# Second attention of a two-layer AdaLN kernel: the causal mask on the diagonal block, as a product on TensorE or as a select on GpSimd

## Chip, cores and metric

One Trainium2 chip, all 8 cores, one launch. Two neighbouring cores take the same batch of 1024 tokens; there are four batches. The metric is device time in microseconds (us) of the slowest core. PE is TensorE, DVE VectorE, ACT ScalarE, POOL GpSimd, SP the queue that issues the DMAs.

## What is computed

Two layers with modulation by a condition vector: a state-space layer, a first attention with experts (causal, 8 heads), a second attention (causal, 16 heads of width 64), and a block with attention and experts. Only the second attention is touched:

```python
Q = jnp.einsum('bmd,hdk->bhmk', x, P_q)
Kt = jnp.einsum('bmd,hdk->bhmk', x, P_k)
Vt = jnp.einsum('bmd,hdv->bhmv', x, P_v)
logits = jnp.einsum('bhmk,bhnk->bhmn', Q, Kt) * scale
causal = jnp.tril(jnp.ones((m, m), dtype=bool))
logits = jnp.where(causal[None, None], logits, -jnp.inf)
weights = jax.nn.softmax(logits, axis=-1)
o = jnp.einsum('bhmn,bhnv->bhmv', weights, Vt)
y = jnp.einsum('bhmv,hdv->bmd', o, P_o)
```

## The kernel before

The stages follow each other on every engine: state space (`scan_*`), first attention (`att_*(.., True)`), second attention (`att_*(.., False)`, `moe` false), `ffn_*`, `moe_*`. Each engine has its own program in order; the engines meet by semaphores whose steps have names (`S.s_act.upto("e5", r)` waits until step e5 of round r is done).

The second attention has 8 rounds of two heads (h = 0, 1) over 1024 tokens in 8 blocks of 128. Scores are computed with the key block on the partitions. For key block j and head h (u = 2j + h, 16 slots a round, called s0 to s15) PE forms the products of K block j with all queries from block j on: `KA` with `QA` (L1493) and `KB` with `QB` (L1494), both in FP32 parts, in one or two PSUM banks of 512 columns. 8 rows of KB and QB carry the negative row maximum, so the scores come out with it subtracted. On the diagonal block, the first 128 columns of the tile, a bf16 product of `identb` with `mask_kq` (L1497) adds a large negative number above the diagonal. ACT takes the exponential of the tile from PSUM into `Pq` (L1666, steps e0 to e15; four buffers, so e(u) waits until the add of u - 4 is done, and for value product j - 2). POOL adds each exponential tile into `acc` (steps a0 to a15, L1747 for j = 0, L1751 after that); in the last round DVE does the odd ones (L1854, L1857). The sum of `acc` over the partitions is a PE product with ones (L1533), once a round, behind s1 of the next round. PE multiplies the values with `Pq` (steps p0 to p7, L1521): p(j) comes behind s(2j + 3), p7 at the end of the round. ACT copies the output (L1675), takes logarithm (L1646) and exponential of the sum (L1651), DVE multiplies (L1837).

The row maxima for a later round are computed between the slots. Their steps are named in a table of text, `SLOTS[False]`, one line for a slot, three parts divided by bars: ahead of the scores, behind the scores, behind the value product. `x0ij` is for head 0 the product of query block i with keys of half j (L1473, where it holds the diagonal a mask product L1476 follows) and its maximum on DVE (L1818); `qk0` the projection of q and k of head 0 (L644 to L646, three products each of 512 columns, two halves), which ACT copies (L1628, L1629) and DVE splits (L1802, L1805); `V0` the value projection of four token blocks (L1467; ACT copies it at L1633); `twice0` and `dup0` copies on ACT (L1637, L1640); `last0` the transposition of the maxima on PE (L1435), ahead of which DVE closes them with a maximum of four columns (M0, L1783) and behind which it writes QB's rows (R0, L1786). All work in the table is for the round that follows; `OPENING[False]` is the order of the same steps for round 0, ahead of the first slot. ACT works through a slot's steps behind e(u), POOL through add a(u) and, at u = 13 of rounds 0 to 5, the rest of the weights (L1599). The banks that the maxima take are given out in the order of the table.

The table's lines and the opening are written out by hand. `mask_kq` is made in the setup by a select on POOL (L2415); the first attention uses it too. The select of the setup on a 128x128 f32 tile is L2395. L533 is a POOL subtraction of the state-space stage.

Of the kernel before, what the change touches and what calls it, by code (L numbers as in the profile page):

```python
# [16 lines left out]
ALU = mybir.AluOpType  # L17
# [7 lines left out]
P = 128  # L25
NT = T // P
# [12 lines left out]
KR = HD + NT  # L39
# [68 lines left out]
def adaln_kernel(nc, A, out, parts_dram):  # L108
# [5 lines left out]
    with ctx:  # L114
# [4 lines left out]
        def steps(name, names, first=None):  # L119

            return Steps(ctx.enter_context(nc.semaphore(name)), names, first)
# [129 lines left out]
        V1 = cv.take(2, NT, 2, HD)  # L251
# [912 lines left out]
        def steps_of_slot(text):  # L1164

            def step(token):
# [25 lines left out]
                "V71 |  | last1",  # L1192
            ),
            False: (
                " | qk0 twice0 | ",
                " |  | V0",
                " | x030 | ",
                " | x040 x010 | x000",
                " | qk1 | ",
                " | twice1 | ",  # L1200
                " |  | dup0 x020",
                "x041 | x050 | ",
                "x170 x051 x060 |  | ",
                " | x061 x100 V1 x140 x120 x160 | x150",
                "x110 | x071 | ",
                " | x070 | x130 last0 x171",
                " |  | ",
                " | dup1 | x151",
                " |  | x141 x161",
                " |  | last1",  # L1210
            ),
        }
        OPENING = {
# [4 lines left out]
            ),  # L1218
            False: (
                "qk0 qk1 twice0 x040 x030 twice1 x020 x000 x130 V0 x140 x100 x051 x120 x110 x010 "  # L1220
                "V1 x050 x041 x070 x060 x150 x141 x160 dup0 x151 x071 x061 x171 dup1 x161 x170 "
                "last0 last1 "
            ),
        }
        PLAN = {moe: [steps_of_slot(text) for text in SLOTS[moe]] for moe in (True, False)}
# [118 lines left out]
        class Attention:  # L1344

            def __init__(self, tag, moe):
# [28 lines left out]
                for u in range(2 * NT):  # L1375
                    pe += [f"s{u}"] + [f"p{(u - 3) // 2}"] * (u >= 3 and u % 2)
                self.s_pe = steps(tag + "s_pe", pe + [f"p{NT - 1}"])
                self.s_act = steps(tag + "s_act", [f"e{u}" for u in range(2 * NT)] + ["o"])
                self.s_pool = PlannedSteps(sem(tag + "s_pool"), [(f"a{u}", r) for r in range(self.n) for u in range(2 * NT)
                                                                 if r < self.n - 1 or u % 2 == 0])  # L1380
                self.l_dve = PlannedSteps(sem(tag + "l_dve"), [(f"a{u}", self.n - 1) for u in range(1, 2 * NT, 2)])
                self.t_pe = steps(tag + "t_pe", ["sum"])
                self.t_act = steps(tag + "t_act", ["ln", "r"])
                self.t_dve = steps(tag + "t_dve", ["n"])

            def added(self, u, r):

# [25 lines left out]
        def att_pe(pe, moe):  # L1413
# [65 lines left out]
            def scores(u, r, par):  # L1479

                j, h = u // 2, u % 2
                if u < 2:

                    for g in range(2) if r == 0 else (h,):
                        pe.wait_ge(*S.m_dve.upto(f"R{g}", r))
                        pe.wait_ge(*S.m_act.upto(f"kb{g}", r))
                    for at in (2 + 2 * h, 3 + 2 * h):
                        bank_handed_on(at, r - 1)
                pe.wait_ge(*(S.s_act.upto(f"e{u - 2}", r) if u >= 2 else S.s_act.before(f"e{14 + u}", r)))
                for i, q0, q1 in causal(j):  # L1490
                    o = bank(2 + 2 * h + i)[:, q0 - HALF * i:q1 - HALF * i]
                    diag = q0 == P * j
                    mm(o, KA[:, par, h, P * j:P * j + P], QA[:, par, h, q0:q1], start=True, stop=False, skip_group_check=True)  # L1493
                    last = mm(o, KB[0:KR, par, h, P * j:P * j + P], QB[0:KR, par, h, q0:q1], start=False, stop=not diag,  # L1494
                              skip_group_check=True)
                    if diag:
                        last = mm(o[:, 0:P], identb, mask_kq, start=False, stop=True, skip_group_check=True)  # L1497
                last.then_inc(*S.s_pe.step(f"s{u}"))

# [5 lines left out]

            def weighted(j, r, par):

                pe.wait_ge(*S.s_act.upto(f"e{2 * j + 1}", r))
                if j == 0:
                    pe.wait_ge(*S.t_act.upto("ln", r - 1))  # L1510
                    if r == 0:
# [175 lines left out]
        def att_pool(pool, moe):  # L1687
# [44 lines left out]
            def body(r, p, par, behind):  # L1732

                for u in range(2 * NT):
                    j, h = u // 2, u % 2
                    if h == 0 or r < S.n - 1:
                        add(u, j, h, r)
                    maxima(steps_in(moe, p, u))
                    if u == 13 and p + 2 < S.n:
                        rest_of_weights(pool, S, p + 2)  # L1740

            def add(u, j, h, r):

                pool.wait_ge(*S.s_act.upto(f"e{u}", r))
                if j == 0:
                    pool.wait_ge(*S.t_pe.upto("sum", r - 1))
                    pool.tensor_tensor(acc[:, h], Pq[:, 0, h], one_col.to_broadcast([P, T]), ALU.mult  # L1747
                                       ).then_inc(*S.s_pool.step(f"a{u}", r))
                else:
                    pool.wait_ge(*S.s_pool.upto(f"a{u - 2}", r))  # L1750
                    pool.tensor_tensor(acc[:, h, P * j:T], acc[:, h, P * j:T], Pq[:, j % 2, h, P * j:T], ALU.add  # L1751
                                       ).then_inc(*S.s_pool.step(f"a{u}", r))
# [12 lines left out]
        def att_dve(dve, moe):  # L1765
# [81 lines left out]

            def add(u, j, r):

                dve.wait_ge(*S.s_act.upto(f"e{u}", r))  # L1850
                if j == 0:
                    dve.wait_ge(*S.t_pe.upto("sum", r - 1))
                    dve.wait_ge(*S.s_pool.upto("a15", r - 1))
# [786 lines left out]
```

## Time and profile before

| | |
|---|---|
| median of 3 runs | 1359.93 us (1358.31 to 1363.67) |
| the profiled execution, its own time | 1358.41 us |
| its span, slowest core | 1356.6 us (all cores 1348.5 to 1356.6) |
| mean granted TensorE clock of the cores | 0.924 to 0.933 |
| busy share of the span | PE 86%, DVE 66%, ACT 49%, POOL 44% |
| second attention, first scores to last value product | 832.7 to 1104.8 us |

A line of the profile names the program line, the engine, the operation, and output and inputs with their shapes; a tile of the pooled SBUF allocation is called "arena", PSUM "PS". "Idle before" is the time that the engine stood still ahead of an instruction, with what released it. In a timeline the first number is the start in us, the second the time from the first to the last end of the merged instructions, "x8" their count. PEld is the load of weights, which can run beside a matmul. PEclk 1.00 is a granted clock of 2.4 GHz. Windows are in us from the start of the span.

### The profile page before, as it was taken

Reading aid. Unit: us, or ns where it says so; the run is one execution under the profiler, and the core shown is the slowest. Engines: PE = TensorE matmul, PEld = TensorE weight load, DVE = VectorE, ACT = ScalarE, POOL = GpSimd, SP = SyncE. Lnnn points to the kernel's source line nnn. Section 1 sums busy time; section 2 is a strip of 40 time slices with the busy share of each in tenths; the row PEclk is TensorE's granted clock in tenths of the full one; section 3 lists DMA queues with packets and bytes.
Section 4 is the critical chain, followed back from the end, with each engine's and each line's share of the span. In section 5 each row is a group of like instructions: output and inputs, shape, how many; then the busy total and the mean of one; then the engine's idle time right before and its main releaser. Section 6 shows DMA issues by size and latency. Waiting matters only on the chain.

```text
span 1356.6 us, 21020 instructions; the slowest of 8 cores (1348.5 to 1356.6 us)
## 1 busy us (share of the span) xinstructions
PE 1166.3 (86%) x6008; PEld 663.6 (49%) x6008; DVE 900.8 (66%) x1343; ACT 664.0 (49%) x889; POOL 599.8 (44%) x502
## 2 busy tenths in 40 slices
PE   5769999989998768998989978999999996798767
PEld 2546766666676445555533325555555542122123
DVE  3878888878786387787755445667677634677222
ACT  3446666575756333435320034666666633276723
POOL 7746565555554165686720002666666670000000
PEclk9779999999999888899989987999999998599969
DMA  5000000000000100010000000000000020000000
GB/s 172 14 1 3 3 3 3 3 3 4 2 3 2 40 1 1 21 51 2 1 1 16 28 15 7 7 7 7 7 7 1 1 76 0 0 1 1 1 1 8
DMA packets 8748, 17.81 MB, mean 13 GB/s; under 512 B 3200, under 2 KB 5120, under 8 KB 8096
## 3 DMA queue, kind: packets, MB, share of 16 engines
q1 hardware_dynamic: 8640, 16.47, 3.9%
q8 instruction: 55, 0.90, 0.3%
q14 instruction: 53, 0.43, 0.1%
HBM read 15.81 MB, written 0.66 MB: 12 GB/s over the span
## 4 chain that ended last, share of the span: by engine, by line
PE 54%; DVE 17%; ACT 14%; issue 12%; POOL 2%; DVEq 1%; DMA 0%; ACTq 0%; POOLq 0%
PE PS L1521 5%; PE PS L1576 5%; PE PS L1473 4%; PE PS L1493 4%; PE PS L1494 3%; PE PS L2060 2%; DVE arena L1818 2%; PE PS L644 2%; PE PS L2082 2%; PE PS L1533 2%; PE PS L2046 2%; ACT arena L908 2%; DVE arena L2195 2%; PE PS L723 2%; ACT L898 2%
## 5 line engine op out<-in xcount | busy, mean ns | idle before, releaser
L1751 POOL TENSOR_TENSOR arena<-arena 128x896 f32<-128x896 f32 (+6 forms) x154 | 203.4, 1335 | 65.6 <-ACT arena L1666 64.5
L1666 ACT ACTIVATE arena<-PS 128x1024 f32<-128x1024 f32 (+3 forms) x192 | 124.7, 651 | 196.7 <-PE PS L1497 93.6
L1818 DVE TENSOR_REDUCE arena<-PS 128x1 f32<-128x512 f32 (+3 forms) x288 | 149.8, 552 | 60.6 <-PE PS L1476 29.8
L1493 PE MATMUL PS<-QA,KA 128*128 128x512 f32 (+3 forms) x288 | 118.5, 412 | 3.7 <-DVE QB L1786 3.3
L1521 PE MATMUL PS<-arena 128*64 128x512 f32 (+3 forms) x576 | 114.1, 502 | 0.6 <-issue 0.5
L1473 PE MATMUL PS<-KA,QA 128*128 128x512 f32 (+3 forms) x288 | 102.7, 408 | 10.1 <-ACT QA L1637 5.6
L1747 POOL TENSOR_TENSOR arena<-arena,one_col 128x1024 f32<-128x1024 f32 x22 | 41.3, 1893 | 151.0 <-ACT arena L1666 86.5
L1494 PE MATMUL PS<-QB,KB 72*128 72x512 f32 (+3 forms) x288 | 100.7, 351 | 0.0
L2195 DVE TENSOR_REDUCE arena<-PS 128x1 f32<-128x512 f32 x128 | 82.5, 686 | 27.3 <-PE PS L2060 26.6
L1473 PEld LDWEIGHTS PS<-KA,QA 128*128 128x128 f32 x288 | 55.1, 201 | 58.4 <-issue 54.8
L2009 POOL TENSOR_TENSOR arena<-arena 128x512 f32<-128x512 f32 x4 | 5.1, 1272 | 169.3 <-ACT arena L2131 169.3
L1075 DVE TENSOR_TENSOR arena<-PS,arena 128x512 f32<-128x512 f32 x64 | 44.1, 689 | 53.5 <-PE PS L723 40.8
L2150 ACT ACTIVATE arena<-PS 128x1024 f32<-128x1024 f32 x64 | 64.4, 1024 | 26.4 <-PE PS L2071 26.3
L723 PE MATMUL PS<-arena 128*128 128x256 f32 x256 | 70.4, 398 | 7.6 <-ACT arena L908 4.5
L1876 DVE TENSOR_TENSOR arena<-arena,PS 128x1024 f32<-128x1024 f32 x36 | 43.6, 1220 | 44.9 <-PE PS L1565 37.0
L898 ACT ACTIVATE arena<-PS 128x512 f32<-128x512 f32 x64 | 38.1, 596 | 72.0 <-PE PS L711 57.5
L1493 PEld LDWEIGHTS PS<-QA,KA 128*128 128x128 f32 x288 | 57.9, 201 | 24.7 <-issue 22.6
L1576 PE MATMUL PS<-arena 128*128 128x512 f32 x128 | 64.9, 632 | 3.9 <-DVE arena L1876 3.9
L2060 PE MATMUL PS<-arena,scan_w 64*128 64x512 bf16 x128 | 48.0, 435 | 17.5 <-DVE arena L2195 17.3
L1087 DVE SCALAR_TENSOR_TENSOR arena<-arena,PS 64x64 f32<-64x64 f32 x192 | 53.8, 280 | 11.9 <-DVE arena L1087 0.5
L556 POOL TENSOR_TENSOR arena<-arena 128x1024 f32<-128x1024 f32 x16 | 38.0, 2374 | 52.7 <-DVE arena L1054 52.7
L1802 DVE TENSOR_TENSOR KA<-PS,KA 64x512 fp32r<-64x512 f32 x48 | 33.3, 695 | 38.9 <-ACT KA L1628 37.9
(347 smaller groups left out, 2845.6 us busy)
## 6 DMA issues: line engine op xcount, KB each, us to landing
scan_w<-in_proj SPq DMA_DIRECT2D x3, 1024.0 KB, 13.7
arena<-in_moe_v SPq DMA_DIRECT2D x4, 512.0 KB, 4.1
arena<-in_moe_out SPq DMA_DIRECT2D x4, 512.0 KB, 4.4
scan_w<-in_ffn_experts SPq DMA_DIRECT2D x1, 2048.0 KB, 10.9
scan_w<-in_scan_out SPq DMA_DIRECT2D x1, 1024.0 KB, 18.5
arena<-in_att_qk SPq DMA_DIRECT2D x8, 128.0 KB, 2.1
arena<-in_mod SPq DMA_DIRECT2D x1, 768.0 KB, 7.9
xT<-in_x SPq DMA_DIRECT2D x1, 512.0 KB, 4.7
```

The source lines that it names most:

```text
L723: last = mm(bank(5)[:, 2 * P * k:2 * P * k + 2 * P], Bro[par][:, P * c:P * c + P], Cblk[:, c].rearrange("n h t -> n (h t)"), start=True, s ...
L898: act.activation(Mx[:, cc % 2, :], bank(4), ACT.Exp).then_inc(*sb_act.step(f"M{cc}"))
L1473: last = mm(B[:, 0:k1 - k0], QA[:, par, h, P * i:P * i + P], KA[:, par, h, k0:k1], start=True, stop=not diag, skip_group_check=True)
L1493: mm(o, KA[:, par, h, P * j:P * j + P], QA[:, par, h, q0:q1], start=True, stop=False, skip_group_check=True)
L1494: last = mm(o, KB[0:KR, par, h, P * j:P * j + P], QB[0:KR, par, h, q0:q1], start=False, stop=not diag, skip_group_check=True)
L1521: last = mm(bank(i)[64 * h:64 * h + 64, q0 - HALF * i:q1 - HALF * i], V1[:, par, j, h, :], Pq[:, j % 2, h, q0:q1], start=(j == 0), stop=(j ...
L1576: last = mm(bank(i), wo_e[:, r % 2, e, :], v2(masked[:, e % 2, :])[i], start=(n == 2), stop=(n == NOUT), skip_group_check=True)
L1666: act.activation(Pq[:, j % 2, h, P * j:T], bank(2 + 2 * h, 2)[:, P * j:T], ACT.Exp).then_inc(*S.s_act.step(f"e{u}"))
L1751: pool.tensor_tensor(acc[:, h, P * j:T], acc[:, h, P * j:T], Pq[:, j % 2, h, P * j:T], ALU.add).then_inc(*S.s_pool.step(f"a{u}", r))
L1818: dve.tensor_reduce(dst, B[:, 0:n], AX.X, ALU.max).then_inc(*S.m_dve.step(name, r))
L2060: mm(bank(6 + h), Qs[g][a][row, P * i:P * i + P], v2(Ks[g][a])[f][row], start=True, stop=True, tile_position=(64 * h, 0)).then_inc(*fm_pe. ...
L2195: dve.tensor_reduce(mhalf[:, 2 * a + h, f, i:i + 1], bank(6 + h), AX.X, ALU.max).then_inc(*fm_dve.step(f"x{a}{n}{h}"))
```

## The change

In the second attention only, PE issues no mask product on the scores. POOL sets the masked half of the diagonal block of each exponential tile to zero with `affine_select`, in place, steps m0 to m15 in the semaphore `s_pool`; the value products, POOL's adds and DVE's adds of the last round wait for these steps and no longer for the exponentials. POOL's order in a round becomes m0, m1, a0, m2, a1, ..., m15, a14, a15. Slot table and opening of the second attention are other ones. The first attention keeps its mask product and its waits.

```diff
             False: (
-                " | qk0 twice0 | ",
-                " |  | V0",
-                " | x030 | ",
-                " | x040 x010 | x000",
+                " |  | qk0",
+                "twice0 |  | V0",
+                " |  | ",
+                " | x030 x010 | x000 x040",
                 " | qk1 | ",
-                " | twice1 | ",
-                " |  | dup0 x020",
-                "x041 | x050 | ",
-                "x170 x051 x060 |  | ",
-                " | x061 x100 V1 x140 x120 x160 | x150",
-                "x110 | x071 | ",
-                " | x070 | x130 last0 x171",
                 " |  | ",
-                " | dup1 | x151",
-                " |  | x141 x161",
-                " |  | last1",
+                "dup0 |  | ",
+                "x041 |  | twice1 x050 x051",
+                "x020 x061 | x160 | V1",
+                "x070 | x140 x060 x150 | ",
+                " | x100 x120 x170 | x071",
+                " |  | ",
+                " |  | ",
+                "x110 x130 | last0 x141 x151 | ",
+                " | x161 | ",
+                "x171 |  | last1 dup1",
             ),
...
             False: (
-                "qk0 qk1 twice0 x040 x030 twice1 x020 x000 x130 V0 x140 x100 x051 x120 x110 x010 "
-                "V1 x050 x041 x070 x060 x150 x141 x160 dup0 x151 x071 x061 x171 dup1 x161 x170 "
-                "last0 last1 "
+                "qk0 qk1 x040 twice0 twice1 x020 dup1 x010 x050 x030 x000 V0 dup0 x041 x141 x170 x140 x110 "
+                "x120 x100 x160 V1 x150 x130 x051 x060 x061 x070 x151 x071 x161 x171 last0 last1 "
             ),
...
-                self.s_pool = PlannedSteps(sem(tag + "s_pool"), [(f"a{u}", r) for r in range(self.n) for u in range(2 * NT)
-                                                                 if r < self.n - 1 or u % 2 == 0])
+                self.s_pool = PlannedSteps(sem(tag + "s_pool"), [(f"{w}{v}", r) for r in range(self.n) for u in range(2 * NT + 1)
+                                                                 for w, v in (("m", u), ("a", u - 1)) if self.in_pool(w, v, r)])
...
+            def weighed(self, u, r):
+
+                return self.s_act.upto(f"e{u}", r) if self.moe else self.s_pool.upto(f"m{u}", r)
...
-                    last = mm(o, KB[0:KR, par, h, P * j:P * j + P], QB[0:KR, par, h, q0:q1], start=False, stop=not diag,
-                              skip_group_check=True)
-                    if diag:
+                    last = mm(o, KB[0:KR, par, h, P * j:P * j + P], QB[0:KR, par, h, q0:q1], start=False,
+                              stop=not (diag and moe), skip_group_check=True)
+                    if diag and moe:
                         last = mm(o[:, 0:P], identb, mask_kq, start=False, stop=True, skip_group_check=True)
...
             def weighted(j, r, par):
 
-                pe.wait_ge(*S.s_act.upto(f"e{2 * j + 1}", r))
+                pe.wait_ge(*S.weighed(2 * j + 1, r))
...
                 for u in range(2 * NT):
                     j, h = u // 2, u % 2
-                    if h == 0 or r < S.n - 1:
-                        add(u, j, h, r)
+                    if moe:
+                        if S.in_pool("a", u, r):
+                            add(u, j, h, r)
+                    else:
+                        diagonal = Pq[:, j % 2, h, P * j:P * j + P]
+                        pool.wait_ge(*S.s_act.upto(f"e{u}", r))
+                        pool.affine_select(out=diagonal, in_=diagonal, compare_op=ALU.is_ge, fill=0.0, base=0, pattern=[[1, P]],
+                                           channel_multiplier=-1).then_inc(*S.s_pool.step(f"m{u}", r))
+                        if S.in_pool("a", u - 1, r):
+                            add(u - 1, (u - 1) // 2, 1 - h, r)
                     maxima(steps_in(moe, p, u))
                     if u == 13 and p + 2 < S.n:
                         rest_of_weights(pool, S, p + 2)
+                if not moe and S.in_pool("a", 2 * NT - 1, r):
+                    add(2 * NT - 1, NT - 1, 1, r)
 
             def add(u, j, h, r):
 
-                pool.wait_ge(*S.s_act.upto(f"e{u}", r))
+                pool.wait_ge(*S.weighed(u, r))
...
             def add(u, j, r):
 
-                dve.wait_ge(*S.s_act.upto(f"e{u}", r))
+                dve.wait_ge(*S.weighed(u, r))
```

## Rows read from the trace of the kernel before

**Rows 1.** Stretches: us; busy PE, PEld, DVE, ACT, POOL; PEclk, DMA share, GB/s.
```profile
869.50:904.00 34.50, 33.45 (x187) 19.08 (x186) 23.59 (x37) 21.90 (x34) 23.02 (x17) 1.00 0.02 6
...
1081.40:1104.80 23.40, 23.19 (x124) 11.15 (x120) 12.53 (x10) 13.29 (x19) 11.21 (x9) 1.00 0.00 0
```

**Rows 2.** Waits of PE from 835 to 1105 us: total us, times, longest.
```profile
PE PS L1435 <- DVE arena L1783: 4.6, 14, 0.5
PE PS L1473 <- DVE QB L1805: 1.8, 6, 0.3
```

**Rows 3.** Timeline of POOL over a round: start, us, engine, line; then of ACT.
```profile
874.20 3.75 POOL L1747 TENSOR_TENSOR arena<-arena,one_col 128x1024 f32<-128x1024 f32 x2 [6.06 <-PE PS L1533]
878.01 6.94 POOL L1751 TENSOR_TENSOR arena<-arena 128x896 f32<-128x896 f32 x3
885.28 4.89 POOL L1751 TENSOR_TENSOR arena<-arena 128x768 f32<-128x768 f32 x3 [0.33 <-ACT arena L1666]
...
901.97 0.73 POOL L1599 TENSOR_TENSOR wqk_lo<-arena,wqk_hi 128x256 fp32r<-128x256 f32 x1
...
909.76 3.75 POOL L1747 TENSOR_TENSOR arena<-arena,one_col 128x1024 f32<-128x1024 f32 x2 [6.18 <-PE PS L1533]
...
896.78 0.49 ACT L1666 ACTIVATE arena<-PS 128x384 f32<-128x384 f32 x1 [0.35 <-PE PS L1497]
```

**Rows 4.** Line 1497 from 832 to 1105 us, its instructions.
```profile
L1497 PE MATMUL PS<-mask_kq,identb x128: 230/231/330, 833.8 to 1103.7; 128*128 128x128 bf16 x128
```

**Rows 5.** Timeline of PE around two score tiles.
```profile
880.50 0.39 PE L1494 MATMUL PS<-QB,KB 72*128 72x512 f32 x1
...
880.73 0.39 PE L644 MATMUL PS<-h_hi,wqk_hi 128*128 128x512 f32 x1
...
882.23 0.28 PE L1494 MATMUL PS<-QB,KB 72*128 72x256 f32 x1
...
882.35 0.23 PE L1497 MATMUL PS<-mask_kq,identb 128*128 128x128 bf16 x1
...
882.39 0.48 PE L1493 MATMUL PS<-QA,KA 128*128 128x512 f32 x1
...
882.71 0.39 PE L1494 MATMUL PS<-QB,KB 72*128 72x512 f32 x1
883.03 0.20 PEld L1521 LDWEIGHTS PS<-arena 128*64 128x64 f32 x4 [0.36 <-issue]
```

**Rows 6.** Timeline of PE, mask product ahead of a value product (L1521).
```profile
899.81 0.28 PE L1494 MATMUL PS<-QB,KB 72*128 72x256 f32 x1
...
899.93 0.23 PE L1497 MATMUL PS<-mask_kq,identb 128*128 128x128 bf16 x1
...
900.09 0.87 PE L1521 MATMUL PS<-arena 128*64 128x384 f32 x4
```

**Rows 7.** POOL's groups by shape, whole run: busy us, mean ns, idle before.
```profile
L533 POOL TENSOR_TENSOR w_lo<-scan_w,w_hi 128x128 fp32r<-128x128 f32 x16 | 22.4, 1399 | 69.5 <-ACT w_hi L846 69.5
...
L2395 POOL TENSOR_SCALAR_AFFINE_SELECT center_w<-center_w 128x128 f32<-128x128 f32 x1 | 0.3, 292 | 0.2 <-POOL eps_col L2394 0.2
```

**Rows 8.** Timeline of ACT (e13, e15) and PE (p7) at a round's end.
```profile
900.59 0.38 ACT L1666 ACTIVATE arena<-PS 128x256 f32<-128x256 f32 x1
...
902.64 0.28 ACT L1666 ACTIVATE arena<-PS 128x128 f32<-128x128 f32 x1 [0.51 <-PE PS L1497]
...
903.48 0.44 PE L1521 MATMUL PS<-arena 128*64 128x128 f32 x4
```

**Rows 9.** Timeline of DVE in the opening of the second attention.
```profile
819.72 2.47 DVE L1818 TENSOR_REDUCE arena<-PS 128x1 f32<-128x512 f32 x6 [1.55 <-PE PS L1473]
```

**Rows 10.** Timeline of DVE: L1837 and L1783 beside POOL, L1837 without.
```profile
880.33 2.94 DVE L1837 TENSOR_TENSOR arena<-arena 128x1024 f32<-128x1024 f32 x1
...
897.77 0.85 DVE L1783 TENSOR_TENSOR arena<-arena 128x4 f32<-128x4 f32 x1
...
1091.58 1.21 DVE L1837 TENSOR_TENSOR arena<-arena 128x1024 f32<-128x1024 f32 x1
```

More of the change, by code:

```diff
@@ L1384, in __init__, with in_pool @@
                 self.t_dve = steps(tag + "t_dve", ["n"])
+            def in_pool(self, w, u, r):
+                return 0 <= u < 2 * NT and (not self.moe if w == "m" else r < self.n - 1 or u % 2 == 0)
+            def weighed(self, u, r):
+                return self.s_act.upto(f"e{u}", r) if self.moe else self.s_pool.upto(f"m{u}", r)
             def added(self, u, r):
```

## Prediction, made before the changed kernel was run

> **What bounds the kernel now.** I first looked at the span and clock of the cores (all eight within 1348.5 to 1356.6 us), then at busy time in stretches, cut where the rounds of the second attention begin. It runs from 832.7 us (first scores) to 1104.8 us. In a middle round PE is busy 33.45 of 34.50 us at a granted clock of 1.00, while DVE has 23.6, ACT 21.9 and POOL 23.0; in the last round PE has 23.19 of 23.40 [rows 1]. Busy PE is not proof, since ends of matmuls are modelled, so I read PE's waits next: from 835 to 1105 us it waited for two things only, 4.6 us in 14 waits for DVE's small maximum (L1783) and 1.8 us in 6 for the split of q and k (L1805) [rows 2]. The first adds of two following rounds start at 874.20 and 909.76, so a round takes 35.56 us [rows 3]. PE is the bound; what ACT, DVE and POOL wait inside this stage is slack. What PE issues less comes off the end, as long as no new wait grows.
>
> **1. The mask product.** 128 of them lie in this stage [rows 4]. A duration of 0.23 us is no price, because matmuls overlap; I take starts. With one inside a score tile: L1494 at 882.23, mask at 882.35, next L1493 at 882.39, its L1494 at 882.71, so the mask takes 0.04 and the 512-column product behind it takes 0.32 [rows 5]. Without one, a 512-column product starts 0.23 after another (880.50, 880.73) [rows 5]. So a mask costs 0.04 + 0.09 = 0.13 us: the FP32 weights behind the mask are not loaded under it. Ahead of a value product (L1521) it costs less: 899.81, 899.93, 900.09 is 0.16 from mask to product [rows 6], and a score product that goes directly to L1521 pays 0.09 over its own spacing anyway (882.71 to 883.03, 0.32 for 0.23) [rows 5], so 0.07 to 0.08 is saved. A round has 16 masks: 14 at 0.13 and 2 ahead of L1521 (slots 11 and 15) at 0.08, 2.0 us. Over 8 rounds **-16.0 us**. Bounds: 0.04 each (5.1) and 0.16 each (20.5).
>
> The Trainium skill (TensorE: Matmul & The Clock Gate, Back-to-back issue gap) gives about 81 ns for each matmul of 128 columns in a sustained stream; by that figure the 128 products are worth 10.4 us, and the forecast would be some 5.6 us later. The spacings above speak for more, as the switch of weights is paid by the next product.
>
> **2. The select on POOL.** The nearest rows are the selects of the setup: 128x128 f32 in 0.29 us; the same shape as a two-input operation, L533, took 1.40 on average, the upper end [rows 7]. I take 0.29, as it is the same operation and size. POOL's round then is 23.0 + 16 x 0.29 = 27.7 us against a PE round of about 33. It is not the bound over a round, but early in one it is: adds a0 to a7 run from 874.20 to 890.17 with one gap of 0.33 [rows 3]. Now a0 comes behind m1, which waits for e1, so it starts at about 875.0, and each add has a select ahead: a7 ends at 875.0 + 3.75 + 6.94 + 4.89 + 7 x 0.29 = 892.6 instead of 890.2. What hangs on it: exponential e(u) waits for a(u-4), value product p(j) for m(2j+1). e11 needs a7 and starts at 896.78 now [rows 3]; masks and moved items take 2 to 3 us off that, 894 at the earliest. p5 needs m11, which stands three short adds behind a7, about 896, and starts at 900.09 now [rows 6], 898 then. Both are met by over 1 us, and so are those between: **0**. Were this cover gone, each us of lateness would be one us a round.
>
> **3. The end of a round.** p7 now waits for m15. In POOL's order m15 stands behind m13, a12, the rest of the weights (rounds 0 to 5), m14 and a13: 0.29 + 0.73 + 0.73 + 0.29 + 0.73 + 0.29 (0.73 is L1599, the same 256 columns as a12 and a13 [rows 3]) and some 0.2 for passing the semaphore, 3.3 us. Now e13 ends at 900.97 and p7 starts at 903.48, 2.5 us later [rows 8]. The new table puts more of PE's work there (last0, x141, x151 behind s13, x161, x171 ahead of s15, against x151, x141, x161), some 0.6 us net of masks. DVE has a fuller end too (R0, the product that writes QB's rows, moves in), and last1, ahead of p7, waits for its maximum. So PE loses between 0 and 1.5 us a round; I take 0.5, for seven rounds **+3.5 us**. The last round has no such filler: its p6 and p7 wait for m13 and m15, and the sum comes behind; e15's end is already what starts p7. One select, two passings of a semaphore and the queue: **+1.0 us** (0.5 to 2).
>
> **4. The table.** All rows of the maxima are the same in number. last0 moves from slot 11 to 13 and x071, the last of its tile, stands in slot 10, so DVE has three us more for it: its half of the 14 waits, 2.3 us, should go. x020, which now takes a bank of q and k ahead of x041, leaves; the 0.3 us wait six times should go or shrink [rows 2]. Together up to 4.1 us; I take **-3.0**, since the work now crowded into slots 7 to 11 can make waits of its own. The two copies twice0 and twice1 only move on ACT, which waits for PE there; no DMA is moved and the SP queue is as before. In the opening DVE idles 1.55 us behind the first five reductions, waiting for PE, which computes V0 ahead of the next [rows 9]; V0 now comes behind six items: **-0.5** (0 to -1.5).
>
> **Sum:** -16.0 + 3.5 + 1.0 - 3.0 - 0.5 = -15.0 us. The profiled execution took 1358.41 us (span 1356.6), giving 1343.4; the median of the runs shown is 1359.93, 1.5 higher, so for a median I say **1344.9 us**. About 0.5% (6.8 us) is what a measurement of this kernel can tell from no change.
>
> **Rivals.**
> (a) **The round's end eats the gain.** If last1 and p7 together wait 1.5 us a round, term 3 is 10.5 instead of 3.5: 1351.9. For it: POOL at the end of a round, which now is free between short adds, will be full, and DVE's small maximum of four columns took 0.85 us where POOL was adding [rows 10]. Against: the filler above. Chance 0.18, about half of it within 0.5%.
> (b) **The masks are nearly free**, only their own 0.04 us: -5.1, with the table's gain and little new waiting, 1355. For it: nothing but the modelled ends; against: the next start after each mask is late by the same 0.09. Chance 0.09.
> (c) **POOL becomes the bound, and the kernel is slower.** A round of POOL is 23.0 + 16x. At x = 0.63 us it meets PE's new 33.1; from x = 0.79 it is over 35.5, and the kernel is slower than before. At 0.95 it is 38.2, +2.6 us for seven rounds: 1378. For it: POOL and DVE do slow each other; L1837 took 2.94 us beside POOL's adds and 1.21 where POOL was idle [rows 10]. Against: three DVE operations a round take two inputs from SBUF, so few of 16 selects can meet one; three meetings of 1.2 us make 31.3 us. Chance 0.05.
> The Trainium skill (SBUF — State Buffer, SBUF: two separate sides) calls this an exclusive lock, held for a whole instruction, between a GpSimd operation and a DVE one with two SBUF inputs; the doubled L1837 agrees. It speaks against moving work to POOL, yet for the few meetings counted above only.
> (d) **Everything fits**: no new waits, all old ones gone: -16.0 - 4.1 - 0.5, with nothing given back, 1339. Chance 0.08.
> The forecast itself has 0.60.
>
> **How the numbers follow.** Faster: 0.60 + 0.08 + 0.10 of (a) = 0.78; same: 0.08 of (a) and 0.09 of (b) = 0.17; slower: 0.05. The range goes down to (d), 1339, and up to 1354, past (a) and close to (b); (c) and part of (b) are left out. Within the forecast's own case the masks (0.11 to 0.14 each) and the stalls give 1341 to 1349.
>
> **What would show it.** In the changed profile: no L1497 behind 832 us; 128 selects of about 0.3 us on POOL, which is busy some 27 to 28 us a round; rounds of 33.1 to 33.5 us with PE still without gaps; new waits of PE for POOL at value products at the end of rounds, about 0.5 us each; the wait L1435 for L1783 about halved. It is wrong if ACT waits for POOL's adds by microseconds early in rounds (case c), or if the starts behind the removed masks do not move up by 0.13 us (b), or if PE waits over 1 us at last1 or p7 (a).

## The result, and the profile after

The change is worth 0.4%: 1355.53 us median (before 1360.69, 11 runs each, taken in turn), ratio 0.9957 with a 95% interval of 0.9946 to 0.9968. The forecast was 1344.9 us and a range from 1339 to 1354; the result lies 1.5 us above that range. In some executions the cores of one die run some 5% longer at a lower granted clock, here in 3 of the changed kernel's 11; the medians in this document take all executions, the ratios leave these out (without them the changed kernel's median is 1354.79 us). The profiled execution took 1356.99 us. Its cores, whose spans were alike before, no longer are:

```profile
core 5: 1341.3 us, clock 0.936
...
core 7: 1355.5 us, clock 0.921
```

To follow that I measured three lengths on each core. **The stage** runs from the first product of the normalization ahead of the second attention (L440) to the first product of the normalization behind it (the same two places of the code in each kernel). **A round** runs from the start of e0 to the start of the next e0 on ACT. **The end** runs from e0 of the last round to the first output product.

| us | before | after |
|---|---|---|
| stage | 325.9 to 326.5 on all cores | 316.3 (cores 4, 5), 318.4 to 319.1 (0, 3, 6), 321.9 to 322.9 (1, 2, 7) |
| first round | 34.7 | 33.2 to 33.8 |
| later rounds | 35.4 to 35.7 | 33.7 to 34.5; but one of 39.67 on core 2, one of 38.00 on core 1, one of 39.01 on core 7 |
| end | 25.1 (26.8 on one core) | 26.5 to 28.3 |

An undisturbed core won 10 us in the stage. Most later rounds take 33.7 to 34.1 us, where 33.1 to 33.5 was forecast, so they are close, but late. Two things went the other way: the end became longer, and three cores have one round that is 4 to 5.5 us longer than the others. The metric takes the slowest core.

**POOL did what was expected of it.** A middle round of core 7 (columns as in rows 1): PE nearly full at a clock of 1.00, POOL 27.2 us busy against the 27.7 forecast.

```profile
868.00:902.00 34.00, 32.92 (x174) 19.50 (x174) 23.38 (x38) 23.19 (x35) 27.22 (x35) 1.00 0.02 7
```

**The long round.** In the slots where the small maximum M0 (now L1800, L1783 before) is due, POOL, DVE and PE of core 7 show this:

```profile
1064.85 1.26 POOL L1768 TENSOR_TENSOR arena<-arena 128x512 f32<-128x512 f32 x1
1066.07 0.28 POOL L1749 TENSOR_SCALAR_AFFINE_SELECT arena<-arena 128x128 f32<-128x128 f32 x1
1066.33 1.00 POOL L1768 TENSOR_TENSOR arena<-arena 128x384 f32<-128x384 f32 x1
1067.30 0.28 POOL L1749 TENSOR_SCALAR_AFFINE_SELECT arena<-arena 128x128 f32<-128x128 f32 x1
1067.56 0.99 POOL L1768 TENSOR_TENSOR arena<-arena 128x384 f32<-128x384 f32 x1
1068.51 0.29 POOL L1749 TENSOR_SCALAR_AFFINE_SELECT arena<-arena 128x128 f32<-128x128 f32 x1
1068.77 0.72 POOL L1768 TENSOR_TENSOR arena<-arena 128x256 f32<-128x256 f32 x1
...
1065.96 3.55 DVE L1800 TENSOR_TENSOR arena<-arena 128x4 f32<-128x4 f32 x1
...
1069.65 0.37 PE L1442 MATMUL PS<-ident,arena 128*8 128x128 f32 x1 [2.37 <-DVE arena L1800]
```

A maximum of four columns, 0.16 us at its best, takes 3.55. It starts while the add at 1064.85 is ending, and ends at 1069.51, when the add at 1068.77 does; POOL starts six more instructions meanwhile, each at once behind the one before. PE's transposition last0 stands still for 2.37 us. And behind the stall comes a second price:

```profile
1064.00:1068.00 4.00, 3.29 (x17) 1.54 (x16) 3.89 (x5) 1.52 (x4) 4.00 (x7) 1.00 0.00 0
1068.00:1070.00 2.00, 0.34 (x2) 0.33 (x2) 2.00 (x3) 0.00 (x0) 1.49 (x3) 0.72 0.00 0
1070.00:1080.00 10.00, 10.00 (x34) 5.63 (x33) 4.91 (x8) 3.55 (x5) 2.26 (x6) 0.50 0.01 2
...
1084.00:1088.00 4.00, 4.00 (x21) 2.11 (x20) 2.17 (x2) 3.12 (x4) 2.62 (x4) 1.00 0.00 0
```

Column seven is PEclk: 1.00 (2.4 GHz) until PE stood, then 0.50 (1.2 GHz) for ten microseconds. In those windows PE counts as full, and issues 34 products in 10 us where it issued 17 in the 3.29 before. So the round is 4.9 us longer than its neighbours, and the stall itself is under half of that; the rest goes with the lower clock.

**The end.** There DVE adds too (L1874), and it, POOL and PE wait on each other:

```profile
DVE arena L1874 <- POOL arena L1749: 5.0, 7, 1.8
...
PE PS L1528 <- POOL arena L1749: 2.5, 6, 0.7
```

These are waits from 1078.7 to 1108 us: all six waits of a value product (L1528) for a select (L1749) in the whole stage are in the last round. The selects are slow as well there, 2.37 us for two where 0.58 is usual:

```profile
1089.59 2.37 POOL L1749 TENSOR_SCALAR_AFFINE_SELECT arena<-arena 128x128 f32<-128x128 f32 x2
```

DVE's additions beside them (L1874), and its multiplication (L1854), both with two inputs in SBUF:

```profile
1087.71 2.87 DVE L1874 TENSOR_TENSOR arena<-arena 128x896 f32<-128x896 f32 x1 [1.83 <-POOL arena L1749]
1090.50 1.30 DVE L1854 TENSOR_TENSOR arena<-arena 128x1024 f32<-128x1024 f32 x1
1092.13 2.43 DVE L1874 TENSOR_TENSOR arena<-arena 128x768 f32<-128x768 f32 x1 [0.32 <-POOL arena L1749]
```

These waits are the same on all cores, and with them alone the end is 26.5 us (core 4). The rest, up to 28.3, is the clock. Core 0 waits as long for the same things as core 4, and has an end of 27.7; windows of core 4, then of core 0 (columns as in rows 1):

```profile
1092.00:1100.00 8.00, 6.00 (x24) 2.38 (x24) 1.73 (x3) 3.12 (x4) 8.00 (x10) 1.00 0.86 281
...
1092.00:1100.00 8.00, 5.91 (x19) 2.04 (x20) 1.22 (x2) 2.72 (x5) 8.00 (x10) 0.79 0.81 252
```

In this profile and in those of after_again and m_reduce below, 19 of 24 cores have such a stretch in the end, with 27.3 to 28.3 us; the other five have 26.5 or 26.6. Without selects it is rarer, but it comes: core 3 before the change has it, and an end of 26.8.

### The profile page after: what moved, and what is told of

Same layout as the page of the kernel before. It is cut to its first block, busy times and chain, and to the rows that moved or that the text cites. A ratio compares the mean times of both kernels' runs of the same rounds, so it can differ in the third digit from the quotient of the medians.

```text
span 1355.5 us, 21020 instructions; the slowest of 8 cores (1341.3 to 1355.5 us)
## 1 busy us (share of the span) xinstructions
PE 1159.1 (86%) x5880; PEld 665.8 (49%) x5880; DVE 902.2 (67%) x1343; ACT 665.7 (49%) x889; POOL 634.9 (47%) x630
## 4 chain that ended last, share of the span: by engine, by line
PE 57%; DVE 15%; ACT 14%; issue 11%; POOL 2%; DVEq 0%; DMA 0%; ACTq 0%; POOLq 0%
PE PS L1528 6%; PE PS L1583 5%; PE PS L1480 4%; PE PS L1500 4%; PE PS L1501 3%; PE PS L2077 2%; PE PS L644 2%; PE PS L2099 2%; PE PS L1540 2%; PE PS L723 2%; PE PS L2063 2%; PE PS L646 2%; PE PS L645 2%; DVE arena L2212 2%; DVE arena L1835 2%
## 5 line engine op out<-in xcount | busy, mean ns | idle before, releaser
L1768 POOL TENSOR_TENSOR arena<-arena 128x896 f32<-128x896 f32 (+6 forms) x154 | 198.6, 1295 | 11.5 <-ACT arena L1673 11.0
L1835 DVE TENSOR_REDUCE arena<-PS 128x1 f32<-128x512 f32 (+3 forms) x288 | 146.9, 551 | 60.1 <-PE PS L1483 42.6
L1528 PE MATMUL PS<-arena 128*64 128x512 f32 (+3 forms) x576 | 115.5, 507 | 3.2 <-POOL arena L1749 2.5
L1500 PE MATMUL PS<-QA,KA 128*128 128x512 f32 (+3 forms) x288 | 113.9, 401 | 3.4 <-DVE QB L1803 3.3
L1749 POOL TENSOR_SCALAR_AFFINE_SELECT arena<-arena 128x128 f32<-128x128 f32 x128 | 47.3, 371 | 133.1 <-ACT arena L1673 133.0
L2212 DVE TENSOR_REDUCE arena<-PS 128x1 f32<-128x512 f32 x128 | 82.5, 686 | 27.7 <-PE PS L2077 27.1
L2167 ACT ACTIVATE arena<-PS 128x1024 f32<-128x1024 f32 x64 | 64.5, 1025 | 26.8 <-PE PS L2088 26.7
L1501 PEld LDWEIGHTS PS<-QB,KB 72*128 72x128 f32 x288 | 57.2, 198 | 4.5
```

What stands on the lines that cost most here:

```text
L1528: last = mm(bank(i)[64 * h:64 * h + 64, q0 - HALF * i:q1 - HALF * i], V1[:, par, j, h, :], Pq[:, j % 2, h, q0:q1], start=(j == 0), stop=(j ...
L1835: dve.tensor_reduce(dst, B[:, 0:n], AX.X, ALU.max).then_inc(*S.m_dve.step(name, r))
L2167: act.activation(P4[:, k % 2, 2 * a:2 * a + 2].rearrange("p a t -> p (a t)"), bank(2 + 2 * a, 2), ACT.Exp).then_inc(*fa_act.step(f"e{u}"))
L2212: dve.tensor_reduce(mhalf[:, 2 * a + h, f, i:i + 1], bank(6 + h), AX.X, ALU.max).then_inc(*fm_dve.step(f"x{a}{n}{h}"))
```

## The experiments

After the result there were three suspicions. **The held maximum:** M0 reads two inputs from SBUF, POOL has no gap left early enough, so M0 is held off by it. **The last round:** selects stand between exponentials and value products with nothing to fill the time. **The masks:** they were worth less than forecast. The rivals were that the long round is chance, or has to do with the table, and that selects cost time in every round.

### The maximum with one input (m_reduce)

The changed kernel; the two halves of the row maxima go into one tile, and M0 and M1 become a reduction over it, which reads the same eight numbers as one input.

```diff
-dve.tensor_tensor(mcol[:, h, 4:NT], mcol[:, h, 4:NT], mhigh[:, h], ALU.max)
+dve.tensor_reduce(mcol[:, h, 4:NT], mparts[:, h].rearrange("p f i -> p i f"), AX.X, ALU.max)
...
-dst = mhigh[:, h, i - 4:i - 3] if f else mcol[:, h, i:i + 1]
+dst = mparts[:, h, f, i - 4:i - 3] if i >= 4 else mcol[:, h, i:i + 1]
```

> The changed kernel with one edit: in the second attention the maximum of four columns (M0, M1) is a reduction with one SBUF input in place of an operation with two. Theory A (this DVE operation needs what POOL holds, and POOL's queue has no gap when M0 comes, so M0 waits until POOL runs dry; PE waits for it and its clock drops): M0 takes under 0.3 us in every round of every core instead of up to 4.2, no round is longer than 34.5 us, and the slowest core gains 4 to 5 us: about 1350.5 us, ratio 0.9925. Rival B (the reductions of DVE pile up ahead of M0, or the clock drops by itself): M0 is short but PE still waits at last0, rounds of 38 us and more remain on some core, 1355 us, ratio 0.996.

Measured: 1351.26 us, ratio 0.993 (0.9913 to 0.9947). Rounds from the second on are 33.6 to 33.9 us on all eight cores, with not one long one; the end stays at 26.5 to 28.3. All maxima of core 7 in the stage, and the same place of the round with POOL as full as before:

```profile
L1803 DVE TENSOR_REDUCE arena<-arena x16: 160/163/166, 830.4 to 1070.7; 128x4 f32<-128x8 f32 x16
```

```profile
1064.45 1.26 POOL L1768 TENSOR_TENSOR arena<-arena 128x512 f32<-128x512 f32 x1
1065.68 0.29 POOL L1749 TENSOR_SCALAR_AFFINE_SELECT arena<-arena 128x128 f32<-128x128 f32 x1
1065.94 1.01 POOL L1768 TENSOR_TENSOR arena<-arena 128x384 f32<-128x384 f32 x1
...
1065.62 0.17 DVE L1803 TENSOR_REDUCE arena<-arena 128x4 f32<-128x8 f32 x1
```

With the same POOL queue the maximum takes 0.17 instead of up to 4.23 us. The held maximum is the cause of the long rounds: none is left on eight cores, and the three more profiles with this edit below have none either. (The times alone would not show it: the interval of this ratio just touches that of the changed kernel, 0.9946 to 0.9968.) The Trainium skill (SBUF — State Buffer, Who interferes with whom) says that DVE with at most one SBUF input, outside its two-port modes, doesn't contend with GpSimd; this run agrees, with 16 of 16 between 160 and 166 ns.

### The last round with its masks (last_mask), and both at once (both)

The changed kernel, where in round 7 PE masks again and nothing waits for a select:

```diff
+def selects(self, r):
+    return not self.moe and r < self.n - 1
...
-if diag and moe:
+if diag and not S.selects(r):
```

> The changed kernel with one edit: in the last round the diagonal is masked by the product on PE again and nothing waits for a select. Theory: the last round lost 1.4 to 3.2 us because value products and DVE's adds wait for selects that stand behind adds on POOL, so it goes back from 26.5 to 28.3 us to 25.1 to 25.5 us (start of its first exponential to start of the output product); rounds of 38 us and more stay on some core: about 1353.5 us, ratio 0.9945. Rival (the last round is long because of a clock that is still low, or because PE has no other work): it stays over 26.5 us, 1355.5.

Measured: 1354.73 us, ratio 0.9961 (0.9946 to 0.9975). The end is 25.1 us, as before the change, on five cores; on cores 1, 2 and 5 it is 26.3 to 26.7, behind a round of 38.4 to 39.3 with an M0 of 3.55, whose low clock reaches into the end. So the end is mended, and what the long round costs the slowest core still stands; the time as a whole isn't told from the changed kernel's.

> Both edits together. If the two losses are separate they add up: rounds of 33.7 to 34.1 us, none longer, a last round of 25.1 to 25.5: about 1348.5 us, ratio 0.991. If one only uncovers the other, 1351 or more.

Measured: 1351.55 us, ratio 0.9925 (0.991 to 0.9941); again in another batch (both_again) 1351.18, 0.9913 (0.9898 to 0.9928).

> The kernel with both edits once more, beside the next one on the same chip: ratio 0.991 to 0.994, second attention 311.8 to 313.5 us on most cores.

The stage takes 311.7 to 315.2 us on the sixteen cores of the two profiles, so it is 11 to 14.5 us shorter than before, next to the 15 of the forecast. By the ratios the whole kernel is 10 and 12 us shorter, not 14: the part behind the stage takes 234.5 to 235.7 us on 13 of these cores, against 233.6 before, and in both profiles the slowest start of the stage is at 801 or 802 us (797 and 799 before), behind code that is the same. Neither was followed up. This version is faster than the changed kernel too, as the intervals don't touch; it isn't told from m_reduce.

### Both kernels profiled again (before_again, after_again)

> The kernel before, profiled again on this chip: how much of the difference between the profiles lies outside the second attention. If the other stages differ by chance, its second attention begins anywhere between 789 and 801 us and the stretch from the end of the second attention to the end is 233.7 us; second attention 326 us, rounds 35.4 to 35.6, small maximum 0.85 us at most 1.0.

> The changed kernel, profiled again: theory A says that the small maximum M0 waits over 3 us in one round of some cores and not of others, by how POOL's queue stands when it comes, and that those cores have one round of 38 us or more. If it is tied to a place, it is rounds 1 or 6 (as seen so far).

Before: 1360.37 us, rounds as in the first profile, none long, M0 0.85. After: 1364.36 us, with one long round on cores 2, 4, 5 and 7 (37.94 to 39.51 us), and in each of the four an M0 of 3.55 or 4.23; the others have none of either. On cores 4 and 5 the part behind the stage took 242 us instead of 234, so its time isn't compared. With last_mask that makes 10 long rounds on 24 cores, each with a held M0, and none on the 32 cores of m_reduce, both, both_again and both_x041 (below). Which core gets one changes from profile to profile, but not the place: eight of the ten are round 6 (M0 3.55) and two are round 1 (M0 4.23).

What the ten have in common can be read from the starts and ends of the instructions. In the three profiles 82 M0 take 1.3 us or more, and every one of them begins 0.06 to 0.17 us ahead of the end of a POOL addition that has the next instruction right behind it. Those at 0.06 to 0.13 take 1.3 us (61), those at 0.13 to 0.14 take 1.6 (11), and those at 0.14 to 0.17 are the ten; each of the ten ends within 0.02 us of the last POOL instruction ahead of a pause of POOL of 2.7 us or more. In the kernel before, M0 begins 0.83 us ahead of the addition's end and is let in at that end. The place alone isn't enough: in spare_selects (below) the M0 at 902.34 begins 0.12 us ahead of such an end and takes 0.17. So this is an order in three traces, not a cause that was tested: no run moves an M0 by a tenth of a us and nothing else.

### The table and the selects apart (table_only, old_table)

table_only is the kernel before, masks and waits as they were, with the new `SLOTS` and `OPENING`; old_table is the changed kernel with the old ones.

```diff
 # table_only, on the kernel before; old_table has the reverse, on the changed kernel
-                " | qk0 twice0 | ",
+                " |  | qk0",
...
-                " | x070 | x130 last0 x171",
+                "x110 x130 | last0 x141 x151 | ",
```

> The kernel before with the new slot table and opening and nothing else: mask product on PE, no select. By my prediction's fourth term rounds are 0.4 us shorter than 35.44 and the opening 0.5: 1357, ratio 0.9975. If PE's waits only move (as the changed kernel's profile shows) rounds stay at 35.3 to 35.6, only the opening gains 0.7: 1360, ratio 0.9995.

> The change without its table: selects on POOL, no mask product in the second attention, but slots and opening as before. Theory A: last0 stands in slot 11 right behind POOL's busiest part, so M0 waits for a gap of POOL's queue in most rounds, for 2 us and more, and PE with it: 1360 us or more, ratio 1.00, the table is what makes the change pay. Rival (the table is worth nothing by itself): 1355 us, ratio 0.996, rounds of 33.7 to 34.2.

table_only: 1356.38 us, ratio 0.9977 (0.9957 to 0.9997); rounds 34.7 to 34.9 us (on core 2 three of 35.0 to 35.2), stage 321.1 to 321.3 on five cores and 319.5 to 322.0 on the others. Small maxima from 860 to 1105 us (busy us, mean ns, idle before), then PE's waits for them from 835 to 1112:

```profile
L1782 DVE TENSOR_TENSOR arena<-arena 128x4 f32<-128x4 f32 x14 | 2.3, 163 | 1.5
```

```profile
PE PS L1434 <- DVE arena L1782: 2.9, 7, 0.4
```

In the kernel before, every second one took 0.85 us [rows 10], with a mean of:

```profile
L1783 DVE TENSOR_TENSOR arena<-arena 128x4 f32<-128x4 f32 x14 | 7.6, 546 | 1.5
```

So the table alone takes 5.0 us out of the stage, and M0 is short. PE still waits for it 2.9 us in seven times, where it waited 4.6 in 14, and the 1.8 us of waits for the split of q and k [rows 2] are gone.

old_table: 1368.67 us, ratio 1.0074 (1.0046 to 1.0103). I expected held maxima; they took 0.49 to 0.54 us (the last one 0.76), so that was wrong. What grew is other waits, over the stage:

```profile
ACT arena L1674 <- POOL arena L1769: 19.3, 10, 2.3
...
PE PS L1529 <- POOL arena L1750: 7.9, 12, 0.9
...
PE PS L1443 <- DVE arena L1801: 4.5, 7, 0.9
```

Twelve value products wait for selects, where in the changed kernel six do, all in the last round. Rounds vary from 34.5 to 36.9 us. Selects alone, on the old order, make the kernel slower; the new table is what hides them.

### Masks without selects (no_mask, mask_gone_old_table)

Both have no mask product and no select, with nothing in their place: the first on the new table, the second on the old one.

```diff
 # mask_gone_old_table, on the kernel before
-                    if diag:
+                    if diag and moe:
                         last = mm(o[:, 0:P], identb, mask_kq, start=False, stop=True, skip_group_check=True)
```

> The changed kernel's table without any mask in the second attention, neither product nor select (the scores above the diagonal stay in): what the mask product costs and what the selects add. As predicted (0.13 us a mask and waits gone) rounds are 33.0 us. If a mask costs 0.10 us (1.6 to 1.7 us a round, as the changed kernel's undisturbed rounds suggest) they are 33.6 to 33.8 and the selects cost nothing in a middle round. The last round 23.3 to 23.8. M0 short, no round of 38: about 1347.5 us, ratio 0.990.

> The kernel before without its mask product on the scores and nothing in its place (the scores above the diagonal stay in); old table. The first term of the prediction alone: -2.0 us a round, rounds of 33.4, stage 16 us shorter, ratio 0.988. If part of what PE gives up turns into waits for ACT and DVE, as the pair with the new table showed (34.73 to 33.71 with selects, 33.9 without), -1.0 to -1.5 us a round, rounds of 34.0 to 34.4, ratio 0.992.

no_mask: 1353.31 us, ratio 0.9942 (0.9921 to 0.9964). Rounds 33.8 to 34.1 us, the last full one 34.9 or 35.0 on four cores; the end 23.6 to 25.4. The longer ones go with a granted clock of 0.5 again: on core 0 PE waits 0.72 us ahead of `last1` at 1068.84 us, and from 1070 to 1076 the clock is 0.5. M0 takes 0.96 us here. With selects and the reduction (m_reduce) rounds are 33.67 in the median against 33.95. PE's waits for DVE differ by as much, 5.1 + 1.8 us in seven rounds here and 3.4 + 1.7 there, so the selects cost a middle round nothing that can be seen, and an M0 of 0.96 costs some 0.3.

mask_gone_old_table: 1349.94 us, ratio 0.9907 (0.9889 to 0.9925), not told from both_again. Rounds 34.3 us against 35.4; the end 23.72 against 25.10. The last round has no filler and hardly a wait, so it gives the price of a mask plainly. Core 0 before, and then without masks, at the same two places:

```profile
1097.44 0.34 PE L1494 MATMUL PS<-QB,KB 72*128 72x384 f32 x1
1097.62 0.23 PE L1497 MATMUL PS<-mask_kq,identb 128*128 128x128 bf16 x1
1097.79 1.08 PE L1521 MATMUL PS<-arena 128*64 128x512 f32 x4
...
1099.02 0.28 PE L1494 MATMUL PS<-QB,KB 72*128 72x256 f32 x1
1099.14 0.23 PE L1497 MATMUL PS<-mask_kq,identb 128*128 128x128 bf16 x1
1099.18 0.37 PE L1493 MATMUL PS<-QA,KA 128*128 128x256 f32 x1
1099.38 0.28 PE L1494 MATMUL PS<-QB,KB 72*128 72x256 f32 x1
```

```profile
1091.22 0.33 PE L1494 MATMUL PS<-QB,KB 72*128 72x384 f32 x1
1091.49 1.08 PE L1521 MATMUL PS<-arena 128*64 128x512 f32 x4
...
1092.72 0.28 PE L1494 MATMUL PS<-QB,KB 72*128 72x256 f32 x1
1092.84 0.28 PE L1493 MATMUL PS<-QA,KA 128*128 128x256 f32 x1
1092.96 0.28 PE L1494 MATMUL PS<-QB,KB 72*128 72x256 f32 x1
```

Inside a slot pair 0.36 becomes 0.24, a mask of 0.12; ahead of a value product 0.35 becomes 0.27, 0.08. In the last round, where nothing is filled in, four masks stand ahead of a value product (slots 9, 11, 13 and 15); in slots 0 to 7 the mask is followed by the second bank's scores. From the first L1493 of the last round to its sum (L1533) it is 24.71 us before (1078.90 to 1103.61) and 23.22 without (1073.74 to 1096.96): 1.49 us for 16; with the one short wait in it taken off (0.17 us before, 0.28 without) it is 1.6, 0.10 each. Place by place the twelve others cost 0.08 to 0.14, 0.11 in the mean, and the four ahead of a value product 0.06 to 0.08.

In the middle rounds 34.3 is only 0.4 less than the 34.7 of spare_selects (next), which has the masks and a short M0, because other waits come up; PE from 835 to 1112 us:

```profile
PE PS L1473 <- DVE QB L1805: 3.8, 6, 0.6
PE PS L1473 <- DVE arena L1818: 2.5, 7, 0.4
PE PS L1435 <- DVE arena L1783: 1.9, 7, 0.3
```

### Selects that nobody needs (spare_selects)

The kernel before, with 128 selects more on POOL, ahead of its adds; they write a tile that nobody reads.

```diff
+                    if not moe:
+                        pool.wait_ge(*S.s_act.upto(f"e{u}", r))
+                        pool.affine_select(out=spare, in_=Pq[:, j % 2, h, P * j:P * j + P], ...)
```

> The kernel before with 128 selects added on POOL into a tile that nobody reads, each ahead of its add; the mask product stays. What POOL's time alone costs: if POOL has room for them (second term of the prediction) rounds stay at 35.4 to 35.6 and the time at 1360.5, ratio 1.000. If a fuller POOL holds up DVE's operations with two SBUF inputs (theory A), the small maximum grows from 0.85 to 1.5 us and more, PE waits for it at last0, and rounds are 36 us or more, ratio 1.003.

Measured: 1357.65 us, ratio 0.9958 (0.9943 to 0.9974): more work, and faster, which neither of the two expectations had. Rounds are 34.6 to 34.8 us instead of 35.4 to 35.7. The kernel before, and then this one, around M0 and last0:

```profile
897.80 0.50 PE L1473 MATMUL PS<-KA,QA 128*128 128x512 f32 x1
...
898.76 0.27 PE L1435 MATMUL PS<-ident,arena 128*8 128x128 f32 x1 [0.38 <-DVE arena L1783]
```

```profile
902.37 0.50 PE L1475 MATMUL PS<-KA,QA 128*128 128x512 f32 x1
...
902.78 0.27 PE L1437 MATMUL PS<-ident,arena 128*8 128x128 f32 x1
...
902.34 0.17 DVE L1790 TENSOR_TENSOR arena<-arena 128x4 f32<-128x4 f32 x1
```

The selects shift POOL's adds, M0 comes as one of them ends instead of 0.83 us earlier, and PE goes from L1475 to last0 in 0.41 us instead of 0.96. Rounds are 0.75 us shorter. M0 isn't the only thing that moved: the multiplication of the tail (L1837), 2.94 us beside POOL in the kernel before [rows 10], takes 1.3 here, and PE's waits for the split of q and k go from 1.8 us to 0.5 or nothing. On core 7 PE's waits for DVE fall by 3.8 us in seven rounds, of which M0 has 2.5. The table's gain has the same size (34.7 a round in table_only), and a short M0 too. That a free place for M0 is the main part of both is argued from this; a reduction for M0 in the kernel before, without anything else, would test it and wasn't tried.

### One step moved (both_x041)

PE waits 1.7 us in seven times for the split of q and k in m_reduce, at x041. Here x041 goes behind the scores of its slot:

```diff
-                "x041 |  | twice1 x050 x051",
+                " | x041 | twice1 x050 x051",
```

> Both edits, and x041 moved from ahead of the scores of slot 7 to behind them. PE waits about 0.4 us ahead of x041 in each round until DVE has split the bank that it takes. If that wait is hidden by the scores, rounds are 33.3 to 33.4 instead of 33.7, 2 us in all: ratio 0.990. If DVE and ACT are what is late, it comes back at another item and rounds stay at 33.7.

Measured: ratio 0.9909 (0.9889 to 0.993), not told from both_again. Rounds are 33.6 to 33.7 us, the stage 311.4 to 313.3: 0.1 to 0.3 us less than in both_again on cores with the same opening. The wait was worth next to nothing.

## Why the prediction was wrong

Three steps failed. The masks were to give 16.0 us, or 12.5 after 3.5 of new waits at the ends of the rounds; after all waits they gave 8.9. What a full POOL does to a DVE operation on PE's path had no term in the sum; it costs about 1.4 us on a core without a long round and 4 to 5.5 more on a core with one. And the last round was to cost 1.0 us and costs 2.8, up to 1.8 more where the clock falls. The table erred the other way, by 1.5 us. That the rounds still came near the forecast is in part luck: a gain that was made too large met a table that was made too small.

**1. The masks, -16.0: mis-sized.** From table_only to m_reduce a middle round goes from 34.74 to 33.67 us (medians of all cores), 1.07 where 2.0 was forecast; with 1.4 in the last round that makes 8.9 us. A third of the error is the price: 0.13 was read at one place, ahead of a 512-column product, and the last round has 0.11 in the mean. With 14 masks of 0.11 and the 2 of 0.08, a count that fits the new table's middle rounds, 1.7 us a round leave PE. Another 0.3 is waits: PE's for DVE are 2.9 us in table_only and 3.4 + 1.7 in m_reduce. The last 0.3 no run accounts for. The step "what PE issues less comes off the end" held for about two thirds of what was in fact taken away (1.07 of 1.7). The Trainium skill's 81 ns (TensorE: Matmul & The Clock Gate, Back-to-back issue gap) would have given 10.4 us; the spacings of the last round say 0.10 each, 12.8 for 128, and the kernel got 8.9.

**2. The select at nothing: right in the seven rounds.** It takes 0.29 us, POOL stands at 27 us a round, and no value product of those rounds waits for one. It holds only with the new table: on the old one the same selects make 12 waits and a slower kernel.

**3. The end of a round, +3.5 and +1.0.** PE's waits at `last` are 3.4 us in seven (m_reduce), the size that was set down, but for DVE's maximum and not for POOL; 2.9 of it are in table_only already and belong to the table. So 0.5 is left of the +3.5, and it is one of the waits that term 1 counts. The last round was **mis-sized**: at full clock the end is 23.7 us without masks and selects and 26.5 with selects, so +2.8 and not +1.0. On most cores a stretch of lower clock adds 0.8 to 1.8; it is not the selects' alone, as it comes on some cores without them. The prediction counted one select and its queue. It left out that DVE adds in this round, with two inputs, and that two selects beside it take up to 2.37 us instead of 0.58, at every value product and not only at p7.

**4. The table and opening, -3.5: -5.0 measured.** Right in sign; the opening gave 0.6 of it. The stalls of rows 2 were priced by their waits, 6.4 us, of which 3.5 went, so waits alone don't make up the 5.0. The 0.85 us of rows 10, which stood in front of me, was used only as an argument for rival (a), and not as a cost of the kernel before.

**5. What decided: rival (c)'s mechanism, turned round.** The prediction knew that POOL and DVE hold each other off, counted three meetings a round, and asked what they do to POOL. It never asked what a POOL queue without gaps does to the one meeting that is on PE's path. With the selects POOL is busy without a gap from 1047.67 to 1069.49 us on core 7, which covers M0. On an undisturbed core that costs 0.2 us a round, on 10 of 24 cores once 4 to 5.5. "Three meetings of 1.2 us" was the failed sentence: the size of a meeting was taken from a single instruction's overlap, and a meeting can go on over several of POOL's instructions, in the ten long rounds until POOL had none left.

The bridge in the stage: 326.2 before; table -5.0; masks in seven rounds -7.5, in the last -1.4; makes 312.3. Then the held M0 in the usual way +1.4 (seven rounds of core 4, 237.21 us, against 235.81 on core 7 of m_reduce), selects in the last round +2.8: 316.5, and up to 318.3 where the clock falls in the end. Five cores show 316.3 to 319.1. One long round brings it to 322 and more on the other three. From table_only to the changed kernel, so from masks to selects, the median moved by 0.9 us only, and the intervals of their ratios (0.9977 and 0.9957) overlap.

**Open:** why a few hundredths of a us in M0's start decide whether it gets in after two more POOL instructions (on core 4 in 1.33 us, with no gap in POOL either) or only after six; where 0.3 us of a round's masks went; why the stages behind take 1 to 2 us longer in several of the faster versions.

## What to carry to other kernels

A small instruction on the bound engine's path counts by what can hold it, not by its size: before an engine's queue is filled up, list which operations of other engines it can hold up (here DVE's with two SBUF inputs) and who waits for those, and give the small DVE operation there one SBUF input. Look for it in the kernel before as well: a duration five times the usual, as 0.85 for 0.16 us, is a cost that may be removed by itself. And price a moved step in the last round by itself, since there is no filler, and other engines may do work that they don't do in the rounds before.

## What the hardware showed that wasn't expected

- A DVE operation of four columns and two SBUF inputs, 0.16 us by itself, was held for 3.55 or 4.23 us, while POOL started six or seven instructions back to back. It wasn't let in at the boundaries between them, and the ten that were held so long had all begun in the same 0.03 us ahead of the end of a POOL addition. The Trainium skill (SBUF — State Buffer, SBUF: two separate sides) speaks of a lock that the first one holds for its whole instruction; an 0.85 that ends with the POOL add beside it agrees, the 3.55 is more than one instruction's worth.
- The other way round the same pair costs POOL: a select took up to 1.28 us beside a DVE operation with two SBUF inputs, 0.29 otherwise.
- A stall of 2.37 us of PE was followed by about ten microseconds at 1.2 GHz, which cost more than the stall. One of 0.72 us (no_mask, core 0) was followed by six. Two cores with the same waits can differ in this: in the last round of the changed kernel core 0 lost clock and core 4 didn't.
- More work on POOL made a kernel 0.4% faster. It moved POOL's adds against two DVE operations with two SBUF inputs, and both became shorter (0.85 to 0.17 us, 2.94 to 1.3).
